# Attention scores from 32-row slices of queries and keys, two heads in two row groups, in place of stacked 96-row operands

## What was changed

The stacked buffer, its transfers and their semaphores go. The queries and keys of the second batch get a buffer of their own. The scores of steps s and s+1 (s even) are now issued together: six products each, of 32 rows, head p of the pair in its own group of 32 partitions and its own bank, in turns. Each bank has its own semaphore. A tile's four heads are now consecutive ones (head h is tile h // 4, slice h % 4), and the index of the values and of the attention's output follows. The Sync engine's queue issues its other loads in a new order.

```diff
-    qk = mix_flat[:, 0:2 * DT * S].bitcast(F16).rearrange("p (a t s) -> p a t s", a=4, t=DT)
+    qk = [mix_flat[:, 0:2 * DT * S].bitcast(F16).rearrange("p (a t s) -> p a t s", a=4, t=DT), sb("qk1", [P, 4, DT, S], F16)[:]]
-    q_lo, q_hi, k_hi, k_lo = (qk[:, n] for n in range(4))
-    STACKS = (slice(1, 3), slice(1, 4, 2), slice(0, 3, 2))
-    qk_st = sb("qk_st", [3 * HD, 2, HPT, DT, S], F16)
-    q_st, k_st = qk_st[:, 0], qk_st[:, 1]
+    q_hi, q_lo, k_hi, k_lo = ([qk[b][:, n] for b in range(B)] for n in range(4))
...
-    heads = lambda row, g: row.rearrange("p (t j c) -> p t j c", t=DT, j=HPT)[:, :, g]
+    heads = lambda row, g: row.rearrange("p (t j c) -> p t j c", t=DT, j=HPT)[:, g]
...
-            def stack(b, j):
-
-                if b > 0:
-                    sp.wait_ge(s_full, j * HPT + HPT)
-                for r, parts in enumerate(STACKS):
-                    sp.dma_start(qk_st[HD * r:HD * r + HD, :, j], qk[HD * j:HD * j + HD, parts]).then_inc(stacked[j], 16)
...
             load_toep(0)
-            for u in range(DT - 1):
-                load_rows(u)
-            taken(sp, "K", 0, DT - 1)
-            for j in range(HPT):
-                stack(0, j)
-            for c in range(1, TOEPS):
-                load_toep(c)
+            load_rows(0)
+            load_toep(1)
+            load_rows(1)
+            load_toep(2)
             load_ctx(1)
-            load_rows(DT - 1)
+            load_rows(2)
+            load_rows(3)
...
             def scores(s):
-                (b, h), bank = divmod(s, H), s_ps[s % 2]
-                j, t = divmod(h, HPT)
+
+                b, h = divmod(s, H)
+                t, j = divmod(h, HPT)
                 if s >= 2:
-                    pe.wait_ge(max_done, s - 1)
-                if t == 0:
-                    pe.wait_ge(stacked[j], (b + 1) * 3 * 16)
+                    pe.wait_ge(max_done, s)
+                if j == 0:
+                    taken(pe, "Q", b, t)
+                    taken(pe, "K", b, t)
                 for q0, w, at in ((0, P, 0), (P, S, P)):
-                    mm = nc.tensor.matmul(bank[:, at:at + w], q_st[:, j, t, q0:q0 + P], k_st[:, j, t, 0:w], start=True, stop=True)
-                mm.then_inc(s_full, 1)
+                    for n, (q, k) in enumerate(((q_hi, k_hi), (q_hi, k_lo), (q_lo, k_hi))):
+                        for p in range(2):
+                            rows = slice((j + p) * HD, (j + p + 1) * HD)
+                            mm = nc.tensor.matmul(s_ps[p][:, at:at + w], q[b][rows, t, q0:q0 + P], k[b][rows, t, 0:w],
+                                                  start=n == 0, stop=n == 2)
+                            if at > 0 and n == 2:
+                                mm.then_inc(s_full[p], 1)
...
-                if s < STEPS:
+                if s < STEPS and s % 2 == 0:
                     scores(s)
...
                 if name in "QK":
-                    if a == (1, 0):
-
-                        for j in range(HPT):
-                            act.wait_ge(stacked[j], 3 * 16)
...
-                    if a == (1, 0):
-                        for j in range(HPT):
-                            dve.wait_ge(stacked[j], 3 * 16)
...
-                dve.wait_ge(s_full, s + 1)
+                dve.wait_ge(s_full[s % 2], s // 2 + 1)
```

More of the change, by code:

```diff
@@ L256, in first_half @@
     bank_free = [sem(f"bank_free{p}") for p in range(G)]
-    stacked = [sem(f"stacked{j}") for j in range(HPT)]
-    s_full, max_done, exp_done, t_full, phi_done, plo_done, pv_done, rsum_done, att_done, attb_done = (
-        sem(n) for n in ("s_full", "max_done", "exp_done", "t_full", "phi_done", "plo_done", "pv_done", "rsum_done",
+    s_full = [sem(f"s_full{p}") for p in range(2)]
+    max_done, exp_done, t_full, phi_done, plo_done, pv_done, rsum_done, att_done, attb_done = (
+        sem(n) for n in ("max_done", "exp_done", "t_full", "phi_done", "plo_done", "pv_done", "rsum_done",
                          "att_done", "attb_done"))
@@ L376, in _ @@
                         load_toep(c)
[L377 to L380, removed]
                 if s in (8, 12):
                     load_ctx(s // 4)
-                if s in (12, 16):
-                    stack(1, s // HPT - 1)
                 for u in range(DT, len(UNITS)):
@@ L606, in values @@
                     pe.wait_ge(att_done, s // HPT)
-                head = h % HPT * HPT + h // HPT
                 for q, tiles in ((0, ((0, 0),)), (1, ((0, 1), (1, 2)))):
@@ L611, in values @@
                         ph, pl = pT_hi[s % 2][:, c * P:(c + 1) * P], pT_lo[s % 2][:, c * P:(c + 1) * P]
-                        nc.tensor.matmul(dst, ph, v_hi[b][:, kt, head, 0:VW], start=kt == 0, stop=False)
-                        nc.tensor.matmul(dst, ph, v_lo[b][:, kt, head, 0:VW], start=False, stop=False)
-                        mm = nc.tensor.matmul(dst, pl, v_hi[b][:, kt, head, 0:VW], start=False, stop=kt == q)
+                        nc.tensor.matmul(dst, ph, v_hi[b][:, kt, h, 0:VW], start=kt == 0, stop=False)
+                        nc.tensor.matmul(dst, ph, v_lo[b][:, kt, h, 0:VW], start=False, stop=False)
+                        mm = nc.tensor.matmul(dst, pl, v_hi[b][:, kt, h, 0:VW], start=False, stop=kt == q)
                 mm.then_inc(pv_done, 1)
@@ L657, in take @@
                     to, bias = ((q_hi, bq_s), (k_hi, bk_s))["QK".index(name)]
-                    ins = nc.scalar.activation(to[:, a[1], :], bank[:, 0:S], ACT.Identity, bias=bias[:, a[1]:a[1] + 1])
+                    ins = nc.scalar.activation(to[a[0]][:, a[1], :], bank[:, 0:S], ACT.Identity, bias=bias[:, a[1]:a[1] + 1])
                 if name == "V":
@@ L789, in take @@
                     high, low, bias = ((q_hi, q_lo, bq_s), (k_hi, k_lo, bk_s))["QK".index(name)]
-                    if a == (1, 0):
-                        for j in range(HPT):
-                            dve.wait_ge(stacked[j], 3 * 16)
-                    ins = nc.vector.scalar_tensor_tensor(out=low[:, a[1], :], in0=bank[:, 0:S], scalar=bias[:, a[1]:a[1] + 1],
-                                                         in1=high[:, a[1], :], op0=ALU.add, op1=ALU.subtract)
+                    ins = nc.vector.scalar_tensor_tensor(out=low[a[0]][:, a[1], :], in0=bank[:, 0:S], scalar=bias[:, a[1]:a[1] + 1],
+                                                         in1=high[a[0]][:, a[1], :], op0=ALU.add, op1=ALU.subtract)
                 if name == "V":
@@ L840, in products @@
                 if n == 0:
-                    for j in range(HPT):
-                        dve.wait_ge(stacked[j], B * 3 * 16)
                     full(dve, "A", 0, TT - 1)
```

## The program it belongs to

```python
x = x + attention(layernorm(x))          # the stage of the change
x = x + long_convolution(ctx, ctx, layernorm(x))
x = x + quantised_ffn(layernorm(x))

def attention(x):                        # B=2 a core, S=256, D=512, H=16 heads of HD=32
    q, k, v = (x @ w.T + b for each)     # split into 16 heads of 32
    scores = einsum('bhqd,bhkd->bhqk', q, k) / sqrt(32)
    scores = where(causal, -inf, scores)
    return (softmax(scores) @ v) @ o_w.T + o_b
```

## Where the time went without the edit

| what | value |
|---|---|
| time, median of 3 runs | 253.91 us (252.83 to 255.68) |
| the profiled execution's own time | 252.68 us |
| its span on the slowest core | 250.9 us |
| PE (TensorE matmul) busy | 195.3 us, 78% |
| PE weight loads busy | 151.5 us, 60% |
| DVE (VectorE) busy | 180.6 us, 72% |
| ACT (ScalarE) busy | 131.9 us, 53% |
| POOL (GpSimd) busy | 101.1 us, 40% |
| `qk_st` transfers | 24 of 128 KB, 7.5 us median from issue to landing |
| score products, 96 rows, line 581 | 64, first at 43.8 us, last at 155.4 us |

### One profiled run, no edit

How to read it: one execution, slowest core, us unless ns; L and a number is a source line. 1 busy time by engine, 2 the same in 40 slices (tenths; PEclk the granted TensorE clock), 3 DMA queues, 4 the chain that set the end, 5 groups by cost and what they waited for, 6 DMA issues and landing times. The chain is left out here.

```text
span 250.9 us, 4831 instructions; the slowest of 8 cores (241.4 to 250.9 us)
## 1 busy us (share of the span) xinstructions
PE 195.3 (78%) x1729; PEld 151.5 (60%) x1729; DVE 180.6 (72%) x509; ACT 131.9 (53%) x275; POOL 101.1 (40%) x135
## 2 busy tenths in 40 slices
PE   7549790998889998687789965875973659769993
PEld 3338680778778887686688954855541438435551
DVE  0456831475998978878788779995738997677974
ACT  2163660278686687775968595500445113627750
POOL 1106760267545659476637220100230313236622
PEclk9957998699999999999999998867799798979999
DMA  5999299972509959998710000000800000000112
GB/s 112 305 293 224 100 287 284 268 270 90 167 14 261 284 115 275 347 274 243 196 60 0 3 1 3 1 2 0 277 0 0 0 0 3 0 0 4 40 44 84
DMA packets 18673, 30.91 MB, mean 123 GB/s; under 512 B 1279, under 2 KB 9625, under 8 KB 18521
## 3 DMA queue, kind: packets, MB, share of 16 engines
q1 hardware_dynamic: 18217, 29.94, 41.2%
q10 hardware_dynamic: 432, 0.66, 1.6%
HBM read 26.30 MB, written 1.14 MB: 109 GB/s over the span
## 5 line engine op out<-in xcount | busy, mean ns | idle before, releaser
L715 ACT ACTIVATE prob<-masked,negmax 128x128 f32<-128x128 f32 x64 | 25.7, 449 | 23.7 <-DVE negmax L874 23.2
L547 PE MATMUL g_ps<-kv_s,toep 128*128 128x288 f16 (+3 forms) x128 | 29.2, 245 | 7.4 <-POOL kv_s L433 6.2
L433 POOL TENSOR_TENSOR kv_s<-kv_f,kv_s 128x576 f16<-128x576 f32 x16 | 20.5, 1280 | 28.0 <-ACT kv_s L730 28.0
L548 PE MATMUL g_ps<-kv_s,toep 128*128 128x288 f16 (+3 forms) x128 | 28.8, 245 | 0.0
L1069 POOL TENSOR_TENSOR up<-up,gate 128x512 f32<-128x512 f32 (+1 forms) x12 | 15.2, 1268 | 33.3 <-ACT gate L1280 33.2
L549 PE MATMUL g_ps<-kv_s,toep 128*128 128x288 f16 (+3 forms) x128 | 27.0, 245 | 0.0
L874 DVE CUSTOM_DVE_ANT_0 masked<-s_ps,mask_f 128x128 f32<-128x128 f32 x64 | 20.1, 351 | 6.7 <-PE s_ps L581 6.6
L492 PE MATMUL g_ps<-xT,wqkv 128*128 128x256 f16 x64 | 19.4, 303 | 4.0 <-DVE xT L787 3.3
L1164 PE MATMUL gate_ps<-wqkv,xiT 128*128 128x512 bf16 (+1 forms) x48 | 12.7, 392 | 10.9 <-DVE gate L1404 10.8
L440 POOL TENSOR_SCALAR w_rows<-w_rows,w_inv 128x512 f32<-128x512 f32 (+1 forms) x15 | 14.2, 945 | 15.5 <-DVE w_inv L911 15.5
L903 DVE TENSOR_REDUCE w_max<-w_rows 128x2 f32<-128x1024 f32 (+1 forms) x15 | 19.7, 1316 | 0.9 <-DMA w_rows<-in_w 0.9
(11 more groups left out here) (207 smaller groups left out, 587.9 us busy)
## 6 DMA issues: line engine op xcount, KB each, us to landing
toep<-taps_split SPq DMA_DIRECT2D x16, 512.0 KB, 6.4
w_rows<-in_w SPq DMA_DIRECT2D x11, 512.0 KB, 5.7
qk_st<-mix SPq DMA_DIRECT2D x24, 128.0 KB, 7.5
w_rows<-in_w SPq DMA_DIRECT2D x4, 704.0 KB, 9.1
c_in<-in_ctxr SPq DMA_DIRECT2D x4, 384.0 KB, 8.0
s_b<-w_scales SPq DMA_DIRECT2D x1, 1408.0 KB, 6.1
x_sb<-in_x SPq DMA_DIRECT2D x2, 512.0 KB, 12.1
y<-in_wqT SPq DMA_DIRECT2D x1, 1024.0 KB, 10.2
```

The source lines that it names most:

```text
L433: nc.gpsimd.tensor_tensor(low, kv_f[:].rearrange("p n c -> p (n c)"), high, ALU.subtract).then_inc(kv_low, 1)
L547: nc.tensor.matmul(dst, th[:, 0, cols], kv[:, 0, 0:(LT - d) * YW], start=d == 0, stop=False)
L548: nc.tensor.matmul(dst, th[:, 0, cols], kv[:, 1, 0:(LT - d) * YW], start=False, stop=False)
L715: ins = nc.scalar.activation(prob[s % 2][:, at:at + w], masked[s % 2][:, at:at + w], ACT.Exp, bias=negmax[:, s % 2, t:t + 1], scale=-1.0)
```

## A guess before measuring

Bounds: TensorE's 6.42 us idle at the attention loop's head and the low clock after it, then a loop coupled to VectorE and ScalarE. Start -9.4 us, added costs +3.5, sum -5.9: 248.0 us, range 243.5 to 253.0.

## On the chip

The edit saved 2.6% of the run time.

| | before | after |
|---|---|---|
| time, median of 5 runs | 253.91 us | 248.46 us |
| ratio | | 0.9738, 95% interval 0.9681 to 0.9795 |
| span of the slowest core in the profile (core 1 in both) | 250.9 us | 246.1 us |
| spans of all cores | 241.4 to 250.9 us | 237.4 to 246.1 us |

The kernel became faster by 2.6%, 5.45 us between the medians. The medians are of all runs; the ratios leave out runs in the chip's slower state, such as the one of 257.67 us after the change.

The account below looks back on a forecast made before the run.

Parts of the forecast that it names:

- the wait of 6.4 us is removed: Head of the attention loop: TensorE's wait for the last restacking transfer goes, since first scores need only long-taken queries and keys.
- the crowded queue: Load queue: 24 transfers of 128 KB go from it; mentioned without a time of its own in the sum.
- at full clock after the stop, -2.5 us: After the loop-head wait: TensorE hardly stops, so about half of the 5 us at half clock goes, 2.5 us.
- the second batch's projections, -0.5 us: Second batch's projections: they no longer wait for the first batch's buffer, 0.5 us gained, an estimate.
- the row groups work side by side: Scores, 16 pairs of heads: mostly side by side, +0.16 us each, +2.6 us; with weight loads, part hidden, +3 us.
- the closer wait of a pair, +0.5 us: Attention loop: a pair waits for maxima of the head just before, not two before, and results come in bursts; +0.5 us.
- strongest case to the other side: Scores: row groups one after the other, +10.2 us; closer wait 0.3 us in 15 pairs, +4.5; against -9.4, 259.2 us.

## Review

### Why the prediction was right, and in which step it was not

The forecast was 248.0 us, a gain of 5.9; measured were 248.46 us and 5.45. The main cause of the gain is that twelve restacking transfers no longer sit in the middle of the one load queue. Issuing them kept the Sync engine's queue busy from 32.06 to 43.87 us before the change (7.7 to 12.2 us over the cores of all kernels that have them), and the head of the attention loop had to wait for whatever came last out of it. That is shown by two kernels that differ in the place of the transfers and in the order of the loads around them: with the transfers added back to the changed kernel at their old place, and no engine of the loop waiting for them, it took 255.3 us; with the same transfers issued behind the loads that the loop needs first, 248.2 us. How much the order of the other loads does by itself was not run; in the first of the two kernels the three loads of weight rows ahead of the transfers held the queue for 2.42 us, the transfers for 11.32 us.

- Forecast: the wait of 6.4 us is removed. That came true on the slowest core, where the stretch from the last transposes to the first scores fell from 6.7 to 0.2 us; over the cores it was 4.8 us in the median. The reason given is the step that failed: the first scores need only queries and keys that are long there, so the time is gained. With the waits taken out and the transfers left in place, the scores did start 0.2 us after the transposes, and in the third step TensorE stood still for 4.92 us, until the load of the taps it needs, issued behind the transfers, had landed. With the transfers put ahead of all weight rows in the kernel before, the wait for them vanished just as well, VectorE waited 5.3 us for weight rows, and the time was 251.9 us, hardly less than the 253.3 us of before beside it. The prediction gave the crowded queue a clause and no term of the sum; it was the cause, and the wait its symptom. The gain forecast for the wait came because the same change also took the transfers out of the queue; to that extent it is luck.
- Forecast: at full clock after the stop, -2.5 us; the second batch's projections, -0.5 us. The mechanism was right on the core it was read from: the granted clock from 40 to 50 us went from 0.66 to 1.00, and products that had taken 0.21 us each took 0.11. On core 0, idle for 2.94 us there before the change, the granted clock had stayed at 1.00 from 30 to 50 us, so nothing could be gained from it. The head as a whole, from the last transposes to the first low parts of the probabilities, fell by 6.2 us in the median of the cores and by 8.3 us on the slowest (16.5 to 8.2), where 9.4 us were forecast. A wait of 1.06 us for the transposed inputs, hidden under the long one before, came out, and the rows had been read from the core with the longest wait. The 0.5 us of the second batch was not measured by itself; ScalarE's wait of 3.4 us for the transfers is gone.
- Forecast: the row groups work side by side, a pair costs +0.16 us, about +3 us with losses. They do: the products start in twos, 3 to 5 ns apart. A pair costs +0.27 us, since after its last two products the next, a transpose over all rows, starts 198 ns later, where 256 columns take 105 to 109 ns: about 90 ns go there. That is 4.3 us over 16 pairs. The loop from the first to the last low parts of the probabilities became 2.5 us longer. Up to step 27 it was 1.5 us, so most of the 4.3 is hidden in TensorE's gaps. The last 1.0 us had no term in the forecast: on four of the eight cores the granted clock fell to 0.50 near the end of the loop, and their last two steps took 7.4 to 7.6 us, where the other cores took 5.8 to 6.3 and all cores before 5.8 to 6.0. That the whole came near +3 us is in part luck.
- Forecast: the closer wait of a pair, +0.5 us. TensorE waited for these maxima once, ahead of the last pair, for 1.5 to 1.8 us on every core (1.71 us on the slowest, the line below), and on no core before the change. With the high-by-high products alone, 4 of the 12, this wait was 1.8 us as well, and the loop's stretches were 10.5, 90.7 and 11.9 us against 10.4, 90.6 and 11.7 before: +0.4 us in all, though TensorE had 0.06 us a pair less to do than before. That fits the size, but the wait came once and not in every pair, and its price was not measured by itself.

```profile
149.78 0.50 PE L568 MATMUL s_ps<-qk 32*128 32x128 f16 x6 [1.71 <-DVE negmax L853]
```

- The forecast's strongest case to the other side, products one after the other, did not come; not even with the program's order changed so that three products of one head stand together did the time rise (247.7 us).

The misses of size offset each other in part: the head gave 1 to 3 us less than forecast, the loop cost about 1 us less. That the total came within 0.5 us is luck to that extent.

### What to carry to other kernels

A wait for a transfer can be the sign of a queue: before it is removed, look at what stands behind the transfer in the same queue, and when that is due. Count the pieces and not only the bytes: here 1.5 MB in twelve transfers took 11.8 us of the issuing queue on the slowest core before, and the 2.1 MB of three weight loads just ahead of them 2.42 us. Moving the twelve behind the urgent loads was worth as much as deleting them (248.2 and 248.5 us). Where a core's cost or wait goes into a forecast, read it on several cores: here the same stretch lay between 3.2 and 6.7 us.

### What the runs showed of the hardware that was not expected

Products in different row groups were not held to the program's order. With three products of one head ahead of three of the other in the program, twice over, the product that signals the first head's scores is the ninth of twelve in the program; in all 128 pairs of the eight cores it was the eleventh to start, next to the last one. So two products of the second row group had started ahead of it. The Trainium skill, "TensorE: Matmul & The Clock Gate", section "The mechanism", has products start and end strictly in program order; this run's records differ, and the measurement decides.

Going over from 32-row products to a 128-row one cost about 90 ns each time (198 ns from the last start, for 256 columns that take 105 to 109 ns otherwise). With 96-row products before the same step took 108 ns. The last two 32-row products each signal a semaphore, where one 96-row product did; which of the two differences costs the 90 ns was not separated.

The issue of the twelve transfers has two parts. Issued ahead of the weight rows they took 7.7 to 7.8 us on every core, with 0.59 us for a single one in the median; issued behind weight rows, 8.0 to 12.2 us. So about 7.7 us are theirs with little in front of them, and the rest, up to 4.5 us, was seen only with the weight rows in front. With the transfers issued last, their traffic made no difference that could be measured.

In the kernel with the transfers back and no waits, the taps' load was issued behind them and landed at 50.02 us on core 1, 1.0 us after the last transfer (49.02). The Trainium skill, "DMA: Bandwidth & Descriptors", section "Queues, rings and completion order", says that each DMA engine consumes the descriptors of a ring in order. The landings agree with that; the order within one DMA engine is not shown by any run here.
